# Making half of the next slot but one's keys ahead of the scores

## The chip, the cores and the metric

One core of a Trainium2 chip runs the whole kernel in one launch. The metric is the device time of an execution, in microseconds (us).

## The reference

Four transformer blocks of different kinds run over 32 sequences of 128 tokens, 256 features and 16 heads of 16. The cut below keeps what the changed code computes: the projections of queries and keys, the scores and the softmax.

```python
# block 0: one 16x16 matrix for all heads; keys and values from ctx, queries from x
v = value.reshape(B, -1, HEADS, HEAD_DIM) @ wv
k = key.reshape(B, -1, HEADS, HEAD_DIM) @ wk
q = query.reshape(B, -1, HEADS, HEAD_DIM) @ wq
scores = einsum('bqhd,bkhd->bhqk', q, k)
out = einsum('bhqk,bkhd->bqhd', softmax(scores / 16), v) @ w_out + b_out
x = layernorm(out + query); x = layernorm(relu(x @ w_ff1 + b_ff1) @ w_ff2 + b_ff2 + x)
# block 1: cross attention with 256x256 projections, keys from ctx, then layernorm
# block 2: causal self attention (keys from x), cross attention (keys from ctx),
#          then a mixture of 8 experts, 2 for each token
x = layernorm(x + attn(x, x, x, causal=True))
x = layernorm(x + attn(x, ctx, ctx, causal=False))
x = layernorm(x + moe(x))
# block 3: window attention with one key head, a gate and an RMS norm
```

## The kernel before

The program has three parts in time. In the attention part the four attentions of blocks 0 to 2 (called layers 0 to 3 in the code) run for all sequences. The expert part and the combine part, with block 3's attention, follow it. The change lies in the attention part alone.

The attention part is a line of *slots*. One slot is one attention of one sequence. Four sequences make a round (`NS` = 4), and a round has 16 slots (`TPI`): `tau` 0 to 3 are layer 0 of its four sequences, 4 to 7 layer 1, 8 to 11 layer 2 (the causal self attention, with its keys from `xT`), 12 to 15 layer 3 (keys from `cT`). Eight rounds give 128 slots, written out in order, so that each engine runs one fixed list of instructions and waits on semaphores. There is no planner; the order in `run` of each engine is the schedule.

In slot `tau` an engine works on several slots at once: `now` is slot `tau`, `nxt` the next one, `nn` the next but one, `prev` the one before, `ff` the one two before, `rk_` three before. Slots with `tau` 3 to 6 carry the feed-forward layer of block 0 and are the heavy ones (`ff_behind`); the twelve others are light. PE does this in a light slot, in this order:

- `scores(now)`: approximate scores in bf16 into the banks `ps_scores` (L826 or L833 for the masks, L859 for the products). It waits until the four exponentials of the slot before have read these banks (`probs_ready`).
- `project_qk(nxt)`: the next slot's keys (L773) and queries (L807; layer 0 has both in L802), into `ps_qk`. It waits until VectorE (DVE) has taken the lower halves of the slot before out of that bank (`qk_lo_ready`).
- `router` and `rank` where a slot of layer 3 lies three behind, then `av(prev)` (L924), probabilities times values.
- `maxima_t_apart(now)` (L911): a transpose of the row maxima `mb`, which DVE takes from the scores in one reduction over the four banks (L1555). It waits for these maxima and, in slots with a router, for the router's sum on DVE (L1604, `rt_lg`).
- `xt(nn)`, the transposes of the next but one's input (L712, L727), `fxt(ff, 2)` for layer 0.
- `scores_t(now)`: the exact scores, transposed (L879, L886), after ScalarE (ACT) has copied the transposed maxima to `mT` (L1294). ACT then takes the exponentials (L1301).
- `values(nxt)` (L785, L791) and `wo(prev)` (L937). DVE adds the residual to the latter (L1717) and takes its statistics (L1577 to L1582) before the next maxima.
- `fxt(ff, 3)` if `ff` is of layer 3, which is so at the end of slots 14, 15, 0 and 1: two transposes (L712) that wait until ACT has copied the next slot's values out of the same bank (L1373, `vz_ready`), which it does after the exponentials.
- `ff_hidden(ff)` at the end of slots 2 to 5.

ACT brings queries and keys to SBUF (`qk_evac`, L1287 or L1290, after the normalisation L1314 of the slot two before), DVE takes what the rounding left (`qk_lo`, L1540 or L1543), and GpSimd (POOL) spreads the queries (L2005, L2012).

Each fp32 matmul of this kernel gives two records of a weight load and a matmul in the trace, so that the full keys of a slot are eight records and half of them four.

Of the kernel before, what the change touches and what calls it, by code (L numbers as in the profile page):

```python
# [15 lines left out]
P = 128  # L16
B = 32
D = 256
KC = D // P
# [7 lines left out]
NS = 4  # L27
# [57 lines left out]
def program(nc, a, out, ctx):  # L85
# [9 lines left out]
    def wait(eng, s, value):  # L95

        if isinstance(value, int) and value <= 0:
            return
        eng.wait_ge(s, value)
# [17 lines left out]
    ps_qk = psum("ps_qk", [512])  # L117
# [43 lines left out]
    bd = [cv([P]) for _ in range(3)]  # L161
# [71 lines left out]
    cT = [sb(f"cT{i}", [KC, P]) for i in range(NS)]  # L233
# [115 lines left out]
    xt_sb = sem("xt_sb")  # L349
    ctxt_sb = sem("ctxt_sb")  # L350
# [5 lines left out]
    qk_lo_ready = sem("qk_lo_ready")  # L356
# [349 lines left out]
    def _(pe):  # L706
        mm = nc.tensor.matmul
# [55 lines left out]
        def keys(n, halves=range(KC)):  # L763
            l = n["l"]
            kv = xT[n["s"]] if l == 2 else cT[n["s"]]
            if l == 4:
                wait(pe, ct_loaded[n["s"]], 16 * (n["j"] + 1))
                for c in range(KC):
                    mm(ps_qk[:, D:D + P], w3k[:, c].rearrange("p r d -> p (r d)"), kv[:, c, :], start=c == 0, stop=c == KC - 1)
            else:  # L770
                for o in halves:
                    for c in range(KC):
                        mm(ps_qk[:, D + P * o:D + P * (o + 1)], w_attn[l][1][:, c, P * o:P * (o + 1)],  # L773
                           kv[:, c, :], start=c == 0, stop=c == KC - 1)
# [16 lines left out]
                    last = mm(ps_xv[:, D:2 * D], kv[:, c, :], w_attn[l][2][:, c, :], start=c == 0, stop=c == KC - 1)  # L791
            last.then_inc(v_psum, 1)

        def queries(n):
            l = n["l"]
            src = xT[n["s"]]
            wait(pe, xt_sb, n["t"] + 1)
            if l == 0:
                wait(pe, ctxt_sb, n["j"] * NS + n["s"] + 1)
                for m, (w, x_) in enumerate(((bd[0], src), (bd[1], cT[n["s"]]))):  # L800
                    for c in range(KC):
                        last = mm(ps_qk[:, D * m + P * c:D * m + P * (c + 1)], w, x_[:, c, :], start=True, stop=True)  # L802
            else:
                wq = w3q if l == 4 else w_attn[l][0]
                for o in range(KC):
                    for c in range(KC):
                        last = mm(ps_qk[:, P * o:P * (o + 1)], wq[:, c, P * o:P * (o + 1)], src[:, c, :], start=c == 0, stop=c == KC - 1)  # L807
            last.then_inc(qk_psum, 1)


        def project_qk(n, maxima):

            wait(pe, qk_lo_ready, n["t"])
            wait(pe, mt_sb, maxima)
            if n["l"] == 2:
                wait(pe, xt_sb, n["t"] + 1)
            if n["l"] != 0:
                keys(n)
            queries(n)

        def masked(blocks, strips):

# [117 lines left out]
        def fxt(n, vz_behind):  # L940

            t = n["t"]
            wait(pe, ln_step, 5 * (t + 1))
            if n["l"] == 0 and vz_behind == 2:
                wait(pe, ff_relu_b, n["j"] * NS + n["s"])
            if vz_behind:
                wait(pe, vz_ready, t + vz_behind + 1)
            transposes(ps_xv, xn[n["s"]], fxt_psum)
# [47 lines left out]
        def run(i, tau, t, first, last):  # L996
            at_ = parts(i, tau, first, last)
            now, prev, ff, rk_, nxt, nn = at_(0), at_(-1), at_(-2), at_(-3), at_(1), at_(2)
            ranked = routed(at_, 7)

            u_of = lambda n: n["j"] * 2 * NS + (0 if n["l"] == 0 else NS) + n["s"]
            ff_behind = rk_["ok"] and rk_["l"] == 0

            def w_free():

                wait(pe, ln_step, 5 * (prev["t"] - 1) + 1)
                if ff_behind:
                    wait(pe, ffln_step, 5 * (rk_["j"] * NS + rk_["s"]) + 1)
                if rk_["ok"] and rk_["l"] == 3:
                    wait(pe, rt_lg, rk_["j"] * NS + rk_["s"] + 1)  # L1010
                if ranked:
                    wait(pe, rt2_step, RT2 * ranked["j"] + 2)

            if first and tau == 0:
                pe.wait_ge(ld_const, 16)
                pe.wait_ge(consts_ready, 1)
                xt(now, 0)
                attn_loaded(0)
                queries(now)
                values(now, 1)  # L1020
            now["first_l"] = first and now["s"] == 0
            if now["ok"]:
                scores(now)
            if first and tau == 0:
                xt(nxt, 1)
            if ff_behind:
                ff_output(rk_)
                now["ffwait"] = rk_["j"] * NS + rk_["s"] + 1
                maxima_t(now, t + 1)
                if first and tau == NS + 1:  # L1030

                    attn_loaded(2)
                    attn_loaded(3)
                    wait(pe, o_scaled, prev["t"])
                    for l, n_ in ((2, "L2_xattn_sa_bv"), (3, "L2_xattn_ca_bv")):
                        for c in range(KC):
                            last_ = mm(ps_o[:, 2 * (l - 2):2 * (l - 1), :].rearrange("p a b -> p (a b)"),
                                       col[n_][:, c:c + 1].to_broadcast([P, P]), w_attn[l][3][:, c, :], start=c == 0, stop=c == KC - 1)
                    last_.then_inc(bv_psum, 1)
                    pe.wait_ge(bv_ready, 1)  # L1040
                av(prev)
                if ranked:
                    wait(pe, ffln_step, 5 * (rk_["j"] * NS + rk_["s"]) + 1)
                    rank(ranked, ff["t"])
                if ff["l"] == 0:
                    fxt(ff, 2)
                    scores_t(now)

                    if first and nxt["s"] == 0:
                        attn_loaded(nxt["l"])  # L1050
                    wait(pe, mt_sb, nxt["t"])
                    keys(nxt, (0,))
                    xt(nxt, nxt["t"])
                    keys(nxt, (1,))
                    values(nxt, nxt["t"] + 1)
                    queries(nxt)
                    wo(prev, False, w_free)
                else:
                    scores_t(now)
                    wait(pe, mt_sb, nxt["t"])  # L1060
                    wait(pe, qk_lo_ready, nxt["t"])
                    keys(nxt, (0,))
                    xt(nxt, nxt["t"])
                    keys(nxt, (1,))
                    queries(nxt)
                    values(nxt, nxt["t"] + 1)
                    wo(prev, False, w_free)
                    xt(nn, nn["t"])
            else:
                if nxt["ok"]:  # L1070
                    if first and nxt["s"] == 0:
                        attn_loaded(nxt["l"])
                    project_qk(nxt, now["t"])
                if rk_["ok"] and rk_["l"] == 3:
                    if first and rk_["s"] == 0:
                        pe.wait_ge(ld_router, 16 * 2)
                    router(rk_, u_of(rk_), tail=not ff["ok"])
                if ranked:
                    rank(ranked, ff["t"] if ff["ok"] else NT - 1)
                if prev["ok"]:  # L1080
                    av(prev)
                if now["ok"]:
                    maxima_t_apart(now, w_free)
                if nn["ok"] and nn["l"] != 1:
                    xt(nn, nn["t"] - 1)
                if ff["ok"] and ff["l"] == 0:
                    fxt(ff, 2)
                if now["ok"]:
                    scores_t(now)
                if nxt["ok"]:  # L1090
                    if nxt["l"] == 0 and nn["l"] == 0:
                        wait(pe, ctxt_sb, nn["j"] * NS + nn["s"] + 1)
                    if ff["ok"] and ff["l"] == 0:
                        wait(pe, fxt_sb, u_of(ff) + 1)
                    values(nxt, nn["t"] + 1 if nn["ok"] and nn["l"] != 1 else nxt["t"] + 1)
                if prev["ok"]:
                    wo(prev, first and tau - 1 == 0, w_free)
                if ff["ok"] and ff["l"] == 3:
                    fxt(ff, 3 if nxt["ok"] else 0)
            if ff["ok"] and ff["l"] == 0:  # L1100
                ff_hidden(ff, u_of(ff))
        slots(run, pe)


# [12 lines left out]
        for c in range(KC):  # L1117
            last = mm(ps_o[:, 2:4, :].rearrange("p a b -> p (a b)"), bo3[:, c:c + 1].to_broadcast([P, P]), w3g[:, c, :],
                      start=c == 0, stop=c == KC - 1)
# [1124 lines left out]
```

## Time and profile before

| | |
|---|---|
| median of 3 runs | 2120.31 us (2114.21 to 2120.47) |
| the profiled execution | 2119.0 us, of which its span is 2117.2 us |
| PE matmuls, weight loads | 1943.7 us (92%), 1650.0 us (78%) |
| DVE, ACT, POOL | 1442.9 us (68%), 1213.0 us (57%), 1080.9 us (51%) |
| attention part | from 0 to about 1254 us |

The span runs from the first instruction to the last. Busy shares are means over parts that have different limits; within the attention part the slots that the change touches have to be read one by one. A weight load (PEld) runs ahead of its matmul (PE), so that the start of a load tells when PE's queue got past a wait.

### The profile page before, as it was taken

How to read it: one execution, taken by the hardware profiler on the slowest of the kernel's cores; microseconds unless marked ns; L12 is line 12 of the kernel's file. 1: busy time of each engine (PE TensorE's matmuls, PEld its weight loads, DVE VectorE, ACT ScalarE, POOL GpSimd, SP SyncE). 2: the span in 40 equal slices, each digit the busy share in tenths (PEclk: the TensorE clock that was granted, in tenths of full speed). 3: DMA queues.
4: the chain of work that ended last, by engine and by line, in shares of the span. 5: the costliest groups of instructions: out<-in, count | busy, mean ns of one | idle time of the engine just before them, and what ended most of it. 6: DMA issues, size and time to landing. Idle time of an engine off the chain costs nothing.

```text
span 2117.2 us, 70034 instructions
## 1 busy us (share of the span) xinstructions
PE 1943.7 (92%) x26048; PEld 1650.0 (78%) x26049; DVE 1442.9 (68%) x3384; ACT 1213.0 (57%) x3083; POOL 1080.9 (51%) x1592
## 2 busy tenths in 40 slices
PE   5999998998999999999999986999999997899997
PEld 4877877877877777877777765999999996677775
DVE  4577687687787786786786775444444444788886
ACT  3466466466465565565565553555555553677775
POOL 4455475475465565565564655040224002888884
PEclk9999999999999999999999996999999998899999
DMA  8501001001001001001000404121111112222220
GB/s 194 192 2 41 8 22 40 8 22 41 13 20 44 7 24 41 12 20 39 14 22 9 136 16 145 39 78 40 59 60 59 40 40 63 59 73 64 74 67 23
DMA packets 97247, 104.30 MB, mean 49 GB/s; under 512 B 23936, under 2 KB 88192, under 8 KB 96896
## 3 DMA queue, kind: packets, MB, share of 16 engines
q1 hardware_dynamic: 87936, 75.96, 11.9%
q0 software_dynamic: 8704, 25.19, 3.7%
q8 instruction: 160, 2.62, 0.5%
q14 instruction: 63, 0.52, 0.1%
q10 hardware_dynamic: 384, 0.01, 0.0%
HBM read 64.68 MB, written 36.44 MB: 48 GB/s over the span
## 4 chain that ended last, share of the span: by engine, by line
PE 73%; ACT 8%; DVE 7%; issue 5%; POOL 5%; DMA 1%; DVEq 0%; POOLq 0%; another core or an unknown queue 0%; ACTq 0%
PE ps_scores L1135 11%; PE ps_w L1148 10%; PE ps_scores L879 6%; ACT pt_all L1301 5%; PE ps_o L924 5%; PE ps_qk L807 5%; PE ps_w L971 4%; DVE mb L1555 4%; PE ps_qk L773 4%; PE ps_xv L712 3%; PE ps_w L937 3%; PE ps_qk L958 3%; PE ps_xv L958 3%; PE ps_scores L886 2%; PE ps_xv L791 2%
## 5 line engine op out<-in xcount | busy, mean ns | idle before, releaser
L1555 DVE TENSOR_REDUCE mb<-ps_scores 128x16 bf16<-128x2048 f32 x160 | 365.7, 2286 | 67.1 <-PE ps_scores L859 66.6
L1301 ACT ACTIVATE pt_all<-ps_scores 128x512 f32<-128x512 f32 x512 | 263.8, 603 | 47.3 <-PE ps_scores L886 44.3
L1399 ACT ACTIVATE tiles<-ps_scores,b1s 128x128 f32<-128x128 f32 x568 | 154.7, 384 | 202.8 <-PE ps_scores L1135 181.3
L1135 PEld LDWEIGHTS ps_scores<-tiles,w_now 128*128 128x128 f32 x2272 | 266.0, 193 | 4.8 <-issue 1.8
L1135 PE MATMUL ps_scores<-tiles,w_now 128*128 128x128 f32 x2272 | 266.5, 276 | 1.2 <-DVE tiles L1848 1.2
L2028 POOL TENSOR_TENSOR rstd<-ve,neghalf 128x1 f32<-128x1 f32 x192 | 107.2, 558 | 286.7 <-DVE ve L1581 272.3
L1148 PE MATMUL ps_w<-w_split,g_split 128*128 x1136 | 220.2, 347 | 8.0 <-DVE g_split L1867 5.5
L2005 POOL TENSOR_TENSOR qbd_all<-qT,consts 128x512 fp32r<-128x512 f32 x160 | 166.7, 1042 | 80.6 <-ACT kT L1287 72.0
L2012 POOL TENSOR_TENSOR lower<-lower,consts 128x512 fp32r<-128x512 f32 x160 | 167.0, 1044 | 72.7 <-DVE lower L1543 48.0
L1148 PEld LDWEIGHTS ps_w<-w_split,g_split 128*128 128x128 f32 x1136 | 175.5, 191 | 33.6 <-issue 9.0
L1314 ACT ACTIVATE xn<-yb,nb,rstd 128x256 f32<-128x256 f32 x160 | 95.9, 599 | 151.6 <-POOL nb L2035 148.7
L924 PE MATMUL ps_o<-pt_all,vz 128*32 128x128 f32 x5120 | 174.3, 277 | 0.8 <-DVE arena L1705 0.8
L1858 DVE TENSOR_TENSOR tiles<-ps_w,tiles 128x256 f32<-128x256 f32 x71 | 30.2, 425 | 188.1 <-PE ps_w L1148 188.1
L2118 POOL CAST w_split<-w_raw 128x256 fp32r<-128x256 f32 x64 | 23.7, 415 | 250.2 <-DVE g_split L1867 244.8
L924 PEld LDWEIGHTS ps_o<-pt_all,vz 128*32 128x32 f32 x5120 | 131.0, 110 | 23.7 <-issue 13.8
L2140 POOL DMA_INDIRECT arena<-sorted_y,pidx x64 | 63.8, 998 | 163.2 <-DMA sorted_y<-tiles 148.0
L1391 ACT COPY w_now<-w_experts 128x2048 f32 x72 | 140.1, 1947 | 9.9 <-issue 9.9
L937 PE MATMUL ps_w<-arena,oT 128*128 128x256 f32 x512 | 132.4, 381 | 2.1 <-DVE oT L1572 2.1
L1565 DVE STREAM_TRANSPOSE ps_o<-ps_o 128x512 f32<-128x512 f32 x160 | 116.4, 727 | 26.3 <-PE ps_o L924 23.6
L1272 ACT ACTIVATE xT<-ps_xv,cols_all 128x128 f32<-128x128 f32 x256 | 103.8, 457 | 51.5 <-PE ps_xv L712 48.6
L1717 DVE TENSOR_TENSOR yb<-ps_w,xr 128x256 f32<-128x256 f32 x128 | 54.2, 423 | 96.3 <-PE ps_w L937 95.5
L971 PE MATMUL ps_w<-arena 128*128 128x256 f32 x512 | 119.1, 386 | 0.0
(254 smaller groups left out, 4712.9 us busy)
## 6 DMA issues: line engine op xcount, KB each, us to landing
tiles<-sorted_x SPq DMA_DIRECT2D x72, 128.0 KB, 2.0
sorted_y<-tiles SPq DMA_DIRECT2D x71, 128.0 KB, 1.7
w_experts<-in_L_xattn_e_w SPq DMA_DIRECT2D x8, 1024.0 KB, 10.2
w_raw<-in_L_xattn_e_w POOLq DMA_DIRECT2D x8, 1024.0 KB
sorted_x<-zeros SPq DMA_DIRECT2D x8, 640.0 KB
ct_scratch<-cT SPq DMA_DIRECT2D x32, 128.0 KB, 1.8
x_scratch<-x2b_all SPq DMA_DIRECT2D x32, 128.0 KB, 1.7
arena<-x_scratch SPq DMA_DIRECT2D x32, 128.0 KB
```

The source lines that it names most:

```text
L879: mm(ps_s[:, g, PAIR * P * c:PAIR * P * (c + 1)], k_[at_strip, kc, :].bitcast(F32R), q_[at_strip, c].rearrange("p e q -> p (e q)").bitcast ...
L924: last = mm(ps_o[32 * q:32 * q + 32, 2 * par + c, :], vz[p][:, h].rearrange("p a d -> p (a d)"), pt[:, SLOTS * q + PAIR * c + par, :], sta ...
L937: last = mm(ps_w[:, 0:D], oT[:, c, :], w[:, c, :], start=c == 0, stop=c == KC - 1)
L971: last = mm(ps_w[:, 0:D], hT[:, j, :], w_ff2[:, j, :], start=j == 0, stop=j == FC - 1)
L1135: last = mm(ps_s[:, 2 * par + j // 4, P * (j % 4):P * (j % 4 + 1)], w1_now[:, par, c, P * j:P * (j + 1)], xgT[par][:, c, :], start=c == 0, ...
L1148: return mm(ps_w[:, 0:n], g_split[:, g_, j, :].bitcast(F32R), w2_split[:, bass.ds(odd * (2 * FC * D) + j * 2 * D, n)].bitcast(F32R), start ...
L1301: nc.scalar.activation(pt[:, 4 * g:4 * g + 4, :].rearrange("p h q -> p (h q)"), ps_s[:, g, :], ACT.Exp, bias=bias, scale=LAYER[l]["scale"] ...
L1391: nc.scalar.copy(w1_now[:, par].rearrange("p c n -> p (c n)"), w1f[:, bass.ds(e * (KC * FF), KC * FF)]).then_inc(w1_copied, 1)
L1399: last = nc.scalar.activation(gT[:, j, :], ps_s[:, 2 * par + j // 4, P * (j % 4):P * (j % 4 + 1)], ACT.Gelu, bias=b1s[par][:, j:j + 1])
L1555: V.tensor_reduce(mb[:].rearrange("p (g r) -> p g r", g=BANKS)[:, :, 0:SLOTS], ps_s[:].rearrange("p g (h k) -> p g h k", h=SLOTS), AX_X, A ...
L2005: G.tensor_tensor(qbd[p].bitcast(F32R), qT[:].unsqueeze(2).to_broadcast([P, KC, PAIR, P]), hmask.unsqueeze(1).unsqueeze(3).to_broadcast([P ...
L2012: G.tensor_tensor(qbd_lo.bitcast(F32R), qT_lo.unsqueeze(2).to_broadcast([P, KC, PAIR, P]), hmask.unsqueeze(1).unsqueeze(3).to_broadcast([P ...
```

## The change

A new function `keys_head(nn)` is called at the end of a light slot, behind `wo` and behind `fxt(ff, 3)` where there is one, and so ahead of the next slot's `scores`. It makes the first half of the keys of the next slot but one (two of four matmuls; for layer 0 both of the block matmuls, which are all the keys) into `ps_qk`, after waiting for `qk_lo_ready` of the slot between, and for `ctxt_sb` (layer 0) or `xt_sb` (layer 2). `project_qk`, behind the scores, then makes only the other half and the queries, or in layer 0 the queries alone. The call stands at the end of `tau` 7 to 15, 0 and 1, so that the slots with a shorter projection are 8 to 15, 0 (not the first), 1 and 2. Layer 1 has no head.

```diff
--- before.py
+++ after.py
@@ -791,13 +791,25 @@
                     last = mm(ps_xv[:, D:2 * D], kv[:, c, :], w_attn[l][2][:, c, :], start=c == 0, stop=c == KC - 1)
             last.then_inc(v_psum, 1)
 
-        def queries(n):
+        def keys_head(n):
+
+            wait(pe, qk_lo_ready, n["t"])
+            if n["l"] == 0:
+                wait(pe, ctxt_sb, n["j"] * NS + n["s"] + 1)
+                for c in range(KC):
+                    mm(ps_qk[:, D + P * c:D + P * (c + 1)], bd[1], cT[n["s"]][:, c, :], start=True, stop=True)
+            else:
+                if n["l"] == 2:
+                    wait(pe, xt_sb, n["t"] + 1)
+                keys(n, (0,))
+
+        def queries(n, keys_too=True):
             l = n["l"]
             src = xT[n["s"]]
             wait(pe, xt_sb, n["t"] + 1)
             if l == 0:
                 wait(pe, ctxt_sb, n["j"] * NS + n["s"] + 1)
-                for m, (w, x_) in enumerate(((bd[0], src), (bd[1], cT[n["s"]]))):
+                for m, (w, x_) in enumerate(((bd[0], src), (bd[1], cT[n["s"]]))[:2 if keys_too else 1]):
                     for c in range(KC):
                         last = mm(ps_qk[:, D * m + P * c:D * m + P * (c + 1)], w, x_[:, c, :], start=True, stop=True)
             else:
@@ -808,15 +820,15 @@
             last.then_inc(qk_psum, 1)
 
 
-        def project_qk(n, maxima):
+        def project_qk(n, maxima, headed=False):
 
             wait(pe, qk_lo_ready, n["t"])
             wait(pe, mt_sb, maxima)
             if n["l"] == 2:
                 wait(pe, xt_sb, n["t"] + 1)
             if n["l"] != 0:
-                keys(n)
-            queries(n)
+                keys(n, (1,) if headed else range(KC))
+            queries(n, not headed)
 
         def masked(blocks, strips):
 
@@ -1070,7 +1082,7 @@
                 if nxt["ok"]:
                     if first and nxt["s"] == 0:
                         attn_loaded(nxt["l"])
-                    project_qk(nxt, now["t"])
+                    project_qk(nxt, now["t"], headed=tau >= 2 * NS or 0 < tau < NS - 1 or (tau == 0 and not first))
                 if rk_["ok"] and rk_["l"] == 3:
                     if first and rk_["s"] == 0:
                         pe.wait_ge(ld_router, 16 * 2)
@@ -1097,6 +1109,8 @@
                     wo(prev, first and tau - 1 == 0, w_free)
                 if ff["ok"] and ff["l"] == 3:
                     fxt(ff, 3 if nxt["ok"] else 0)
+                if nn["ok"] and (tau >= 2 * NS - 1 or tau < NS - 2):
+                    keys_head(nn)
             if ff["ok"] and ff["l"] == 0:
                 ff_hidden(ff, u_of(ff))
         slots(run, pe)
```

## Rows read from the trace of the kernel before

**Rows 1.** Windows, busy us (instructions) of each engine, granted clock, DMA share, GB/s.

```profile
181.00:1254.00 1073.00, 1000.04 (x15257) 829.23 (x15256) 808.75 (x1986) 618.72 (x1563) 628.06 (x893) 1.00 0.09 29
```

**Rows 2.** Waits: who waited for whom, us in total, times, longest us.

```profile
DVE mb L1555 <- PE ps_scores L859: 66.6, 58, 5.9
```

**Rows 3.** Chain that ended last, in order of time: start us, us, what.

```profile
773.52 1.09 PE ps_qk L773 x8
```

**Rows 4.** Timeline, weight loads, slot 9 of round 5: start us, us, [idle before].

```profile
740.82 0.84 PEld L937 LDWEIGHTS ps_w<-arena,oT 128*128 128x128 f32 x4
...
742.34 0.26 PEld L826 LDWEIGHTS ps_scores<-ident_b,route_all 32*128 32x128 bf16 x16 [0.68 <-issue]
...
742.93 0.97 PEld L773 LDWEIGHTS ps_qk<-xT,arena 128*128 128x128 f32 x8
...
743.82 0.97 PEld L807 LDWEIGHTS ps_qk<-xT,arena 128*128 128x128 f32 x8
...
744.91 0.81 PEld L924 LDWEIGHTS ps_o<-pt_all,vz 128*32 128x32 f32 x32
...
745.92 0.10 PEld L911 LDWEIGHTS ps_w<-ident_b,mb 128*128 128x128 bf16 x1 [0.20 <-issue]
```

**Rows 5.** Timeline of the other engines, the same slot.

```profile
742.10 0.42 DVE L1717 TENSOR_TENSOR yb<-ps_w,xr 128x256 f32<-128x256 f32 x1 [0.85 <-PE ps_w L937]
...
742.59 0.41 PE L859 MATMUL ps_scores<-kT,qbd_all 32*128 32x128 bf16 x16
...
743.37 2.28 DVE L1555 TENSOR_REDUCE mb<-ps_scores 128x16 bf16<-128x2048 f32 x1
...
745.56 0.62 ACT L1290 ACTIVATE kT<-ps_qk,cols_all 128x128 fp32r<-128x128 f32 x2
...
746.19 0.27 ACT L1294 COPY mT<-ps_w 128x128 bf16<-128x128 bf16 x1
```

**Rows 6.** Timeline of slot 13, round 5: maxima and their transpose.

```profile
774.11 2.28 DVE L1555 TENSOR_REDUCE mb<-ps_scores 128x16 bf16<-128x2048 f32 x1
...
776.44 0.10 PEld L911 LDWEIGHTS ps_w<-ident_b,mb 128*128 128x128 bf16 x1 [0.20 <-DVE mb L1555]
```

**Rows 7.** Timeline from slot 15 of round 5 to slot 0 of round 6.

```profile
793.82 0.41 DVE L1540 TENSOR_TENSOR lower<-ps_qk,kT 128x256 fp32r<-128x256 f32 x1
...
795.59 0.40 ACT L1373 COPY vz<-ps_xv 128x256 f32<-128x256 f32 x1
...
796.10 0.20 PEld L712 LDWEIGHTS ps_xv<-consts,xn 128*128 128x128 f32 x2 [1.36 <-DVE st L1577]
...
796.47 0.10 PEld L833 LDWEIGHTS ps_scores<-kmask,ecol_b 32*128 32x128 bf16 x4 [0.17 <-issue]
...
797.15 2.29 DVE L1555 TENSOR_REDUCE mb<-ps_scores 128x16 bf16<-128x2048 f32 x1 [0.62 <-PE ps_scores L859]
...
799.36 0.16 DVE L1604 TENSOR_TENSOR route_all<-ps_w,rb 128x8 f32<-128x8 f32 x1
...
799.63 0.10 PEld L911 LDWEIGHTS ps_w<-ident_b,mb 128*128 128x128 bf16 x1 [0.35 <-DVE mb L1555]
```

**Rows 8.** Timeline of slot 15, round 5: scores and maxima.

```profile
788.65 0.41 PE L859 MATMUL ps_scores<-kT,qbd_all 32*128 32x128 bf16 x16
...
789.11 2.29 DVE L1555 TENSOR_REDUCE mb<-ps_scores 128x16 bf16<-128x2048 f32 x1
```

**Rows 9.** Timeline of slot 15, last round, which has no next slot.

```profile
1251.72 2.29 DVE L1555 TENSOR_REDUCE mb<-ps_scores 128x16 bf16<-128x2048 f32 x1
...
1252.77 0.81 PEld L924 LDWEIGHTS ps_o<-pt_all,vz 128*32 128x32 f32 x32
...
1254.20 0.10 PEld L911 LDWEIGHTS ps_w<-ident_b,mb 128*128 128x128 bf16 x1 [0.62 <-DVE mb L1555]
```

**Rows 10.** Timeline of slot 2, first round.

```profile
40.88 2.29 DVE L1555 TENSOR_REDUCE mb<-ps_scores 128x16 bf16<-128x2048 f32 x1 [0.37 <-PE ps_scores L859]
...
43.23 0.10 PEld L911 LDWEIGHTS ps_w<-ident_b,mb 128*128 128x128 bf16 x1 [0.57 <-DVE mb L1555]
```

## The prediction

> **What bounds the kernel now.** I read the stretches first, to find the part that the change touches. From 181 to 1254 us, seven of the eight rounds of the attention part, PE is busy 1000 of 1073 us, at a granted clock of 1.00, the 2.4 GHz level [rows 1]. That says little, since PE's program fills waits for other engines with work that is not urgent. So the second view is the waits: the row maxima on DVE (L1555) waited 66.6 us for the scores, in 58 slots [rows 2]. In those slots whatever is put ahead of the scores on PE is late for DVE. The third view is the chain: it draws slot 13 through the scores, then the 1.09 us of keys [rows 3], the queries and the product with the values. By it, half of the keys taken out from behind the scores would be worth about half a microsecond in each light slot. I don't take that at its word, since the chain names one of two releasers that may come together. So I went through the timelines of the light slots, engine by engine.
>
> A slot has two joints. At the first, the scores begin: PE must be free and ACT's four exponentials done. At the second, maxima_t (L911) begins: PE must be through keys, queries and av, and DVE through the maxima. The change moves 0.44 us of PE work from behind the first joint to ahead of it. It gains where PE is last at the second joint, and costs where PE is last at the first and DVE is waiting.
>
> *Slots 8 to 11* (32 in all; slot 9 stands for them). PE's loads stop after wo at 741.66 and the scores' masks load at 742.34, 0.68 us later [rows 4]; the exponentials hold them. The scores end at 743.00, but DVE is busy with the sums and statistics that follow wo, and starts the maxima at 743.37 without idling: 0.37 us of cover [rows 5]. The maxima end at 745.65. PE loads its last weights of av by 745.72 and maxima_t at 745.92 [rows 4]. So here PE is last, by a little.
>
> *Slots 12 to 14* (24; slot 13 stands for them). The maxima end at 774.11 + 2.28 = 776.39 and maxima_t loads at 776.44, 0.05 later [rows 6]. How soon can it follow? In slot 2 of the first round PE idled 0.57 us for this and loaded at 43.23, 0.06 after the end of the maxima at 43.17 [rows 10]. That is the least that a row shows, so DVE is last in slots 12 to 14, with nothing to give.
>
> *Slots 15, 0, 1 and 2* (28 behind the change; slot 0 stands for them). Here a second set of transposes, fxt, stands at the end of the slot before. It waits for ACT to copy vz, which ends at 795.99, and loads at 796.10; the scores' first weights load 0.37 after it. DVE has then idled 0.62 us for the scores and begins at 797.15 [rows 7]. In slot 15 DVE is ready just as the scores end: 788.65 + 0.41 = 789.06, the maxima at 789.11 [rows 8]. At the second joint maxima_t waits for the maxima (end 799.44) and for the router's sum behind them on DVE (799.52), and loads at 799.63, 0.19 after the maxima [rows 7]. That this is DVE and not PE is shown by slot 15 of the last round, which has no keys or queries: PE idles 0.62, and maxima_t still loads 0.19 after the end of the maxima (1254.01, 1254.20) [rows 9]. Less work behind the scores buys nothing there.
>
> **The change part by part.** *What moves.* Eight records of the full keys take 743.82 - 742.93 = 0.89 us, 0.11 each [rows 4]; half of the keys is four records, 0.44 us. In layer 0 the two block matmuls that are moved are all the keys, and also four records. No DMA, no ACT, DVE or POOL instruction moves. There are 11 heads a round, less the last two of the last round, where no slot follows: 86. By place: 32 ahead of the scores of slots 8 to 11, 24 ahead of 12 to 14, 28 behind fxt, and 2 in the first round, where nothing of layer 3 is there for fxt.
>
> *The new wait.* The head waits until DVE has taken the lower halves out of ps_qk (qk_lo), and everything behind it on PE, the next scores first, would wait too. In slot 15 qk_lo ends at 794.23, ahead of even fxt's load at 796.10 [rows 7], so I cost it at nothing but the time that PE takes to step over satisfied waits; if that cover were gone, the lateness would go straight to the scores.
>
> *Slots 8 to 11.* The four records meet a gap of 0.68 on the load side; with a stepping gap they need about 0.6. The scores start at best at once, at worst 0.3 late, and the 0.37 of DVE's cover takes either [rows 4, 5]. Behind the scores PE has 0.44 less and reaches maxima_t 0.15 to 0.4 sooner. DVE permits 745.65 + 0.06, so 0.21 of that; ACT permits less, since the copy of mT follows the end of kT's evacuation (745.56 + 0.62) within 0.01 [rows 5], and that evacuation waits for the normalisation, not for PE. Bounds 0 and 0.21 a slot; I take 0.1, as ACT's record is the nearer one: 32 x 0.1 = 3.2 us gained, ends 0 and 6.7.
>
> *Slots 12 to 14.* DVE stays last at the second joint, and the cover at the first is wider. Nothing gained, nothing lost: 0.
>
> *The 28 slots behind fxt.* The scores come later by the four records and by what the waits add. Stepping from fxt to the scores cost PE 0.17 [rows 7]. If that hides under the head, the delay is 0.44 - 0.17 = 0.27; if it is paid twice, ahead of the head and behind it, 0.44 + 0.17 = 0.61. I take 0.45: paid once, as today, since both sets of waits lie on the same sequencer. All of it reaches the maxima, the second joint, scores_t, the exponentials and the next slot: 28 x 0.45 = 12.6 us, ends 7.6 and 17.1. The Trainium skill ("TensorE: Matmul & The Clock Gate", Back-to-back issue gap) states about 81 ns for a load and matmul of 128 columns in a stream; by it the head would be an estimated 0.32 us, this term 9 us and the sum about 2125. This trace has 0.11 us a record in just these matmuls, which decides.
>
> *The two heads of the first round* lie in a start-up slot that waits for loads: within 0.4 us either way, taken as 0.
>
> Sum: 2119.0 (the profiled execution: 2117.2 of span and 1.8 around it) - 3.2 + 0 + 12.6 = 2128.4, so **2128 us**. The median of the runs is 2120.31, 0.06% above the profiled time, and one run was 2114.21; on the median the sum would be 2129.7. Its own ends are 2119.0 - 6.7 + 7.6 = 2119.9 and 2119.0 + 17.1 = 2136.1.
>
> **The rivals.** About 0.3%, 6.4 us, is what a measurement here can tell from no change.
>
> *A, faster: PE is last at the second joint, as the chain draws it.* Then slots 8 to 14 gain about 0.44 - 0.11 = 0.33 each (one record's time off for a later start of the scores), 56 x 0.33 = 18.5 us, against the 12.6 lost behind fxt: 2113. If it held behind fxt as well, the head would be paid back within the slot there, and the time would be about 2101. For it: the chain of waits, and 0.20 of idle before L911 in slots 9 and 13 alike [rows 3, 4, 6]. Against it: 0.05 and 0.06 from the maxima to maxima_t [rows 6, 10]. It decides from 0.34 us a slot on, where 56 slots outweigh 12.6 + 6.4. The Trainium skill ("Perfetto Trace Analysis", Optimization Strategy) points the same way: take the most contended engine, find its gaps and what blocks it. The engine would be PE, and the change fills gaps of it.
>
> *B, no change: behind fxt PE holds the second joint.* The 0.35 us of idle before L911 [rows 7] would be PE's own stepping over its waits; the delay at the scores is then repaid by the shorter projection, and only the 3.2 us are left: 2116. Against it stands the last round's slot 15 [rows 9].
>
> *C, slower still: the cover of slots 8 to 11 breaks.* If the head and its waits cost 0.61 and only 0.1 of the gap can be used for them, the scores are 0.5 late against 0.37: 32 x 0.13 = 4.2 us lost instead of 3.2 gained, with 17.1 behind fxt: 2140.
>
> **How the numbers follow.** The forecast has 0.72: in 0.60 it ends more than 6.4 us up, in 0.12 its low end keeps it within. A has 0.12, of which 0.08 faster and 0.04 within. B has 0.10, within. C has 0.06, slower. So faster 0.08, within 0.26, slower 0.66. The range runs from 2114, which takes in B and the smaller half of A, to 2137, the forecast's upper end; it leaves out A's faster part and C, about 1.4 in 10.
>
> **What would show it.** Right: the maxima's waits for the scores grow from 66.6 to about 79 us; slots 0, 1 and 2 are each about 0.45 longer from maxima_t to maxima_t, slots 12 to 14 keep their length to 0.05, and PE idles longer before L911 there. The head's four records take 0.44. Wrong: slots 12 to 14 get shorter (A), or the slots behind fxt keep their length though their scores are later (B).

## The result, and the profile after

The changed kernel takes 2127.69 us (median of 20 runs, 2119.94 to 2141.97), the kernel before beside it 2119.34 (20 runs, 2114.21 to 2127.23): ratio 1.0041, 95% interval 1.0029 to 1.0052. It is slower by 8.4 us. The profiled execution has a span of 2129.1 us, against 2117.2. The code has moved: L859 is now L871, L911 is L923, L1555 is L1569, and the moved matmuls have L773 (layers 2 and 3) or L800 (layer 0).

The windows over the same seven rounds, columns as in [rows 1]:

```profile
181.00:1265.00 1084.00, 1003.98 (x15263) 838.39 (x15266) 805.31 (x1990) 616.64 (x1566) 626.82 (x894) 1.00 0.09 29
```

PE is busy 1004 us, against 1000, at the same granted clock of 1.00. The ends of the windows are chosen by hand; from the exponentials of the first round's last slot to those of the last round's last slot the traces have 1087.7 us, against 1078.8: 8.9 us longer. The waits (us in total, times, longest) say who idles for it; the third line is the second one's counterpart in the trace of before:

```profile
DVE mb L1569 <- PE ps_scores L871: 78.0, 65, 4.8
PEld ps_w L923 <- DVE mb L1569: 51.9, 94, 1.0
PEld ps_w L911 <- DVE mb L1555: 22.2, 78, 1.7
```

The maxima wait 78.0 us for the scores instead of 66.6 [rows 2]; the forecast was about 79. And PE waits longer for the maxima ahead of their transpose, 51.9 us instead of 22.2: the moved work has left a hole there.

The length of a slot, taken in the timeline from the start of the exponentials of the slot before to the start of its own, in us, as a median over the rounds from the second on (slot 15: the first seven):

| slot | 0 | 1 | 2 | 8 | 9 | 10 | 11 | 12, 13 | 14 | 15 |
|---|---|---|---|---|---|---|---|---|---|---|
| before | 8.04 | 8.40 | 8.17 | 7.79 | 7.79 | 7.79 | 7.79 | 7.38 | 7.56 | 7.83 |
| after | 8.49 | 8.85 | 8.62 | 7.77 | 7.65 | 7.65 | 7.65 | 7.38 | 7.56 | 8.27 |

Slots 3 to 7 are unchanged. The three places of the forecast, in the timeline of the changed kernel (start us, us, idle before). First slot 9 of round 5, beside [rows 4, 5]:

```profile
747.12 0.84 PEld L949 LDWEIGHTS ps_w<-arena,oT 128*128 128x128 f32 x4
747.98 0.63 PEld L773 LDWEIGHTS ps_qk<-xT,arena 128*128 128x128 f32 x4
748.73 0.23 PEld L838 LDWEIGHTS ps_scores<-ident_b,route_all 32*128 32x128 bf16 x16
...
749.67 2.28 DVE L1569 TENSOR_REDUCE mb<-ps_scores 128x16 bf16<-128x2048 f32 x1
...
750.83 0.81 PEld L936 LDWEIGHTS ps_o<-pt_all,vz 128*32 128x32 f32 x32
...
752.00 0.10 PEld L923 LDWEIGHTS ps_w<-ident_b,mb 128*128 128x128 bf16 x1 [0.36 <-DVE mb L1569]
...
752.34 0.28 ACT L1308 COPY mT<-ps_w 128x128 bf16<-128x128 bf16 x1
```

The head (L773, four records) lies in the gap behind wo. DVE starts the maxima without idling, so the cover holds. At the second joint DVE is now last: the maxima end at 751.95 and the transpose loads at 752.00, with PE idle for 0.36. Second, slot 13 of round 5, beside [rows 6]:

```profile
778.30 0.63 PEld L773 LDWEIGHTS ps_qk<-cT,arena 128*128 128x128 f32 x4
...
779.98 2.28 DVE L1569 TENSOR_REDUCE mb<-ps_scores 128x16 bf16<-128x2048 f32 x1
...
782.32 0.10 PEld L923 LDWEIGHTS ps_w<-ident_b,mb 128*128 128x128 bf16 x1 [0.58 <-DVE mb L1569]
```

From the end of the maxima (782.26) to the transpose are 0.06 us, as before. What changed is PE's idle time ahead of it, 0.20 before and 0.58 now: the 0.4 us taken out of the slot have become idle time. The chain, which drew this stretch through the scores and the keys [rows 3], now draws it through DVE:

```profile
778.71 0.43 DVE yb L1731
...
780.07 2.21 DVE mb L1569
782.27 0.05 issue
782.32 0.23 PE ps_w L923
```

Third, slot 15 of round 5 and slot 0 of round 6, behind fxt, beside [rows 7, 8]:

```profile
795.43 2.29 DVE L1569 TENSOR_REDUCE mb<-ps_scores 128x16 bf16<-128x2048 f32 x1 [0.43 <-PE ps_scores L871]
...
802.43 0.20 PEld L712 LDWEIGHTS ps_xv<-consts,xn 128*128 128x128 f32 x2 [1.36 <-DVE st L1591]
803.24 0.10 PEld L845 LDWEIGHTS ps_scores<-kmask,ecol_b 32*128 32x128 bf16 x4
...
803.92 2.29 DVE L1569 TENSOR_REDUCE mb<-ps_scores 128x16 bf16<-128x2048 f32 x1 [1.07 <-PE ps_scores L871]
...
806.40 0.10 PEld L923 LDWEIGHTS ps_w<-ident_b,mb 128*128 128x128 bf16 x1 [0.81 <-DVE mb L1569]
```

DVE idled 0.62 for slot 0's scores [rows 7] and idles 1.07 now; in slot 15 it went from nothing to 0.43. From fxt's load to the scores' first load the time grew from 0.37 to 0.81, by 0.44: the time of the four records. From the end of the maxima (806.21) to the transpose are 0.19 us, as before: nothing is paid back.

### The profile page after: what moved, and what is told of

Read it like the earlier page. It is cut to its first block, busy times and chain, and to the rows that moved or that the text cites. A ratio compares the mean times of both kernels' runs of the same rounds, so it can differ in the third digit from the quotient of the medians.

```text
span 2129.1 us, 70088 instructions
## 1 busy us (share of the span) xinstructions
PE 1951.0 (92%) x26048; PEld 1663.8 (78%) x26049; DVE 1439.1 (68%) x3384; ACT 1209.1 (57%) x3083; POOL 1078.2 (51%) x1592
## 3 DMA queue, kind: packets, MB, share of 16 engines
q1 hardware_dynamic: 87936, 75.96, 11.6%
## 4 chain that ended last, share of the span: by engine, by line
PE 65%; DVE 14%; POOL 8%; issue 7%; ACT 4%; DMA 0%; DVEq 0%; POOLq 0%; another core or an unknown queue 0%; SPq 0%; ACTq 0%
PE ps_scores L1149 12%; PE ps_w L1162 10%; DVE mb L1569 9%; PE ps_scores L891 6%; PE ps_w L949 5%; PE ps_w L983 4%; PE ps_xv L712 3%; PE ps_xv L791 3%; PE ps_qk L819 3%; PE ps_qk L970 3%; PE ps_xv L970 3%; POOL sorted_x L2062 2%; PE ps_o L936 2%; PE ps_scores L898 2%; PE ps_qk L773 1%
## 5 line engine op out<-in xcount | busy, mean ns | idle before, releaser
L1569 DVE TENSOR_REDUCE mb<-ps_scores 128x16 bf16<-128x2048 f32 x160 | 365.5, 2285 | 78.3 <-PE ps_scores L871 78.0
L936 PEld LDWEIGHTS ps_o<-pt_all,vz 128*32 128x32 f32 x5120 | 130.4, 110 | 23.5 <-issue 13.6
```

What stands on the lines that cost most here:

```text
L936: last = mm(ps_o[32 * q:32 * q + 32, 2 * par + c, :], vz[p][:, h].rearrange("p a d -> p (a d)"), pt[:, SLOTS * q + PAIR * c + par, :], sta ...
L1569: V.tensor_reduce(mb[:].rearrange("p (g r) -> p g r", g=BANKS)[:, :, 0:SLOTS], ps_s[:].rearrange("p g (h k) -> p g h k", h=SLOTS), AX_X, A ...
```

## The experiments

Each kernel is compared with the kernel before on the same chip; the medians of that kernel differ by chip (2119 to 2130 us), which the part on the scatters explains at most in part. A ratio with its interval is worked out from the runs and is not the quotient of the two medians; the two can differ by a few us.

**One part of the change alone.** First only the heads ahead of slots 8 to 14, which have cover, then only those behind fxt.

```diff
 # e1
-if nn["ok"] and (tau >= 2 * NS - 1 or tau < NS - 2):
+if nn["ok"] and 2 * NS - 1 <= tau < TPI - 2:
 # e2
+if nn["ok"] and (tau >= TPI - 2 or tau < NS - 2):
```

(and `headed` to match).

> Heads only ahead of the scores of slots 8 to 14 (56 of the 86), none behind fxt. Theory (DVE and ACT are last at the second joint): about 0.1 us gained in each of 32 slots, nothing in 24, so about 3.3 us below before (0.16%), and the slots 15, 0, 1, 2 as long as before (7.83, 8.04, 8.40, 8.18 us from exponentials to exponentials). Rival A (PE is last there): 0.33 in each of 56 slots, 18 us below before, slots 12 to 14 shorter by 0.33.

> The other part alone: heads only at the end of slots 14, 15, 0 and 1, 28 of them behind fxt. Theory: 0.45 us lost in each, 12.6 us above before (0.6%); slots 8 to 14 as before (7.79 and 7.38). Rival B (the shorter projection pays the head back): within 2 us of before.

The first took 2118.84 us against 2129.87 (ratio 0.9948, 0.9935 to 0.9961), the second 2142.39 (1.0067, 1.0051 to 1.0082), +12.5 us. In e1 slots 15, 0, 1 and 2 are 7.83, 8.05, 8.40 and 8.17, as before, and slots 9 to 11 are 7.65. In e2 the four are 8.28, 8.49, 8.84 and 8.62. So the whole loss lies behind fxt, and by the lengths of the slots its size is that of the forecast. The gain, 11 us where 3.3 were expected, is too large: slots 8 to 11 give 3.5 us of it in rounds 1 to 7 of e1's trace. The rest is taken up below.

**The same heads ahead of fxt.** The call is moved up by one line; every head is kept.

```diff
+if nn["ok"] and (tau >= 2 * NS - 1 or tau < NS - 2):
+    keys_head(nn)
 if ff["ok"] and ff["l"] == 3:
     fxt(ff, 3 if nxt["ok"] else 0)
-if nn["ok"] and (tau >= 2 * NS - 1 or tau < NS - 2):
-    keys_head(nn)
```

> All 86 heads, but the one call moved ahead of fxt, into the time in which PE waits for the copy of vz (0.95 to 1.7 us on the load side). Theory: it is the place that costs, not the head; fxt and the scores start when they did, slots 15, 0, 1, 2 are as long as before, and the whole is about 3.3 us below before, as with the hidden heads alone. Rival: the head or its waits cost wherever they stand (the bank, the weight loads): then the four slots are longer than before by 0.2 to 0.45 and the time stays above before by 3 to 9 us.

2117.65 us against 2129.87: ratio 0.9940, 0.9924 to 0.9957. The timeline from slot 15 of round 5 to slot 0 of round 6:

```profile
794.77 0.63 PEld L800 LDWEIGHTS ps_qk<-cT,arena 128*128 128x128 f32 x4
...
796.11 0.20 PEld L712 LDWEIGHTS ps_xv<-consts,xn 128*128 128x128 f32 x2 [0.71 <-DVE st L1591]
...
797.16 2.29 DVE L1569 TENSOR_REDUCE mb<-ps_scores 128x16 bf16<-128x2048 f32 x1 [0.62 <-PE ps_scores L871]
```

Here the head (L800) fills part of the 1.36 us for which PE idles ahead of fxt, fxt is where it was, and DVE's wait is 0.62 again, as in [rows 7]. Slots 15, 0, 1 and 2 are back at 7.83, 8.05, 8.40 and 8.17. It is the place that costs, not the head.

**Half of the keys left out altogether.** This tests rivals A and B: if PE were last at the second joint, taking the work away would show.

```diff
-if nn["ok"] and (tau >= 2 * NS - 1 or tau < NS - 2):
-    keys_head(nn)
```

> The projection makes only the other half of the keys, as after the change, but no head is made at all: half of the keys of 86 slots (all of them in layer 0) is left out, and what stood in the bank is used. PE has 0.44 us less in 86 slots, 38 us in all. Theory: what PE is spared behind the scores is worth nothing in slots 12 to 15, 0, 1 and 2, and about 0.1 in slots 8 to 11: 3 to 4 us below before. Rivals A and B (PE is last at the second joint): 18 us below before where A holds alone, 30 us and more where B holds too.

2123.12 us against 2129.87: ratio 0.9958, 0.9942 to 0.9974. 86 heads of 0.44 us, 38 us of PE work, are gone, and 7 us come back. Slot 13 of round 5:

```profile
773.54 0.26 PEld L871 LDWEIGHTS ps_scores<-kT,qbd_all 32*128 32x128 bf16 x16 [0.68 <-issue]
...
774.57 2.28 DVE L1567 TENSOR_REDUCE mb<-ps_scores 128x16 bf16<-128x2048 f32 x1
...
776.91 0.10 PEld L923 LDWEIGHTS ps_w<-ident_b,mb 128*128 128x128 bf16 x1 [0.65 <-DVE mb L1567]
```

The maxima end at 776.85 and the transpose loads 0.06 later; PE idles 0.65 there. Slots 12 to 14 keep 7.38, 7.38 and 7.56, and slots 15, 0, 1 and 2 their old length. Less PE work behind the scores buys nothing in any of them.

**Layer 3's fxt behind the scores.** If lateness of the scores is what these slots pay for, taking fxt itself out from ahead of them must gain. The call goes from the end of a slot to behind the next slot's scores; once with the change (e7), once on the kernel before, with no head (e8). In the same set, e5: the head of layers 2 and 3 makes all the keys, 0.89 us. And e9, the kernel before again, for its trace on this chip.

```diff
 # e7, e8
-if ff["ok"] and ff["l"] == 3:
-    fxt(ff, 3 if nxt["ok"] else 0)
 ...
 if now["ok"]:
     scores(now)
+if rk_["ok"] and rk_["l"] == 3:
+    fxt(rk_, 3 if now["ok"] else 0)
 # e5
-keys(n, (0,))
+keys(n, range(KC) if n["l"] in (2, 3) else (0,))
```

(and in e5 the projection makes no keys where there was a head).

> All heads, and fxt of layer 3 moved behind the next slot's scores, so that in slots 15, 0, 1 and 2 neither the copy of vz nor fxt stands ahead of the scores. Theory (whatever stands ahead of the scores there is on the path): the scores follow the exponentials (0.15 us after their end) and the head (0.44), which fit into PE's gap of 0.6 to 0.9; against before, slots 0, 1 and 2 get 0.5 to 0.8 shorter until DVE's statistics (ready 0.62, 0.97, 0.97 earlier than the scores today) hold the maxima, slot 15 stays: 21 slots by 0.5 to 0.9 and 3.4 for the others, 14 to 22 us below before. Rival: fxt, now behind the scores, delays ACT's evacuations and the router, and the slots keep their length: within 5 us of before.

> The kernel before with fxt of layer 3 moved behind the next slot's scores, and no head. Theory: the same gain in slots 0, 1 and 2 as with the heads, without the 3.4 us of slots 8 to 11: 11 to 19 us below before. Rival: as for the one with heads, within 5 us of before.

> The heads of layers 2 and 3 make all of the keys (0.89 us in place of 0.44), the projection behind the scores only the queries; layer 0's heads as after the change. It asks how much DVE's cover in slots 8 to 14 bears. After the change the maxima start 0.29 us after the end of the scores in slots 8 to 11 and 0.52 in slots 12 to 14. Theory: 0.44 more in front makes the scores 0.2 late in slots 8 to 11 (32 slots, 5 us), nothing in slots 12 to 14: 5 us above the changed kernel, about 14 above before, slots 8 to 11 at 7.8 to 7.9 us, slots 12 to 14 at 7.38 as before. Rival A (PE is last at the second joint, and gains with every record moved): slots 12 to 14 shorter, and the time below the changed kernel's.

> The kernel before, profiled on the chip of this call. On the chip of the first four experiments the kernel before ran about 10 us longer than its own median elsewhere, and of the experiments there only the one without heads in slots 8 to 11 shows ACT starting the exponentials half a microsecond late in slot 10 of most rounds. Theory one (chance of the chip): this profile shows no such slots and 2115 to 2125 us. Theory two (the period of 7.79 us in slots 8 to 11 brings it about on some chips): on a chip where the kernel before takes about 2130, its slots 9 to 11 show the lateness.

Kernel before on this chip: 2126.81 us. e7: 2103.82 (ratio 0.9892, 0.9871 to 0.9912), the fastest kernel of this study. e8: 2117.26 (0.9953, 0.9936 to 0.9970). e5: 2131.08 (1.0022, 1.0008 to 1.0036). e9: one run of 2121.66. Slot 0 of round 6 in e7:

```profile
787.69 0.63 PEld L800 LDWEIGHTS ps_qk<-cT,arena 128*128 128x128 f32 x4
788.76 0.13 PEld L845 LDWEIGHTS ps_scores<-kmask,ecol_b 32*128 32x128 bf16 x4 [0.44 <-issue]
...
789.35 0.20 PEld L712 LDWEIGHTS ps_xv<-consts,xn 128*128 128x128 f32 x2
789.47 2.29 DVE L1569 TENSOR_REDUCE mb<-ps_scores 128x16 bf16<-128x2048 f32 x1
...
792.24 0.10 PEld L923 LDWEIGHTS ps_w<-ident_b,mb 128*128 128x128 bf16 x1 [0.20 <-issue]
```

The maxima start without any wait, and the head is now free even here. At the second joint PE is last for the first time in such a slot: the maxima end at 791.76, the transpose loads 0.48 later. Slots 0, 1, 2 and 15 are 7.50, 7.85, 7.85 and 7.74: 0.54, 0.55, 0.32 and 0.08 less than before, 10.5 us over seven rounds, in e8 as well. For the three slots 0.5 to 0.8 had been expected; slot 2 falls short, and e8's 9.6 us lie below the 11 to 19 of its text. In e5 slots 9 and 11 are at 7.77 instead of 7.65: a head of 0.89 us is longer than the gap of 0.68, and its gain is gone. Its total, 4.3 us above the kernel before, is far from the 14 of its text; why is taken up in the part on why the prediction was right.

**The scatters of GpSimd.** e9's trace, the same code as before, has slot 10 of five rounds 0.5 us longer than the 7.79 of before, two slots 11 behind them 0.2, and in round 4 slots 9, 10 and 11 by 0.5, 2.3 and 1.6; 7.3 us in all. e2, e5 and e8, which have full keys behind the scores of slots 8 to 11 or a full head, show it too. The profiled run of before doesn't, nor do the kernels with half heads there, but for one: in round 8 of e1 slots 9 and 10 take 13.5 and 11.0 us. In slots 7 to 10 of each round GpSimd issues two scatters of the rows, L2048. Slot 10 of round 5 in a further trace of the kernel before (e12):

```profile
755.89 0.39 PE L886 MATMUL ps_scores<-mT,ecol_b 32*128 32x128 bf16 x16
...
756.26 1.05 POOL L2048 DMA_INDIRECT sorted_x<-x2b_all,posu  x1 [0.17 <-issue]
...
756.84 1.58 ACT L1301 ACTIVATE pt_all<-ps_scores 128x512 f32<-128x512 f32 x3 [1.19 <-PE ps_scores L886]
```

The scatter starts 0.37 us behind the first matmul of the pattern term, and the exponentials 0.95 behind it, though the matmuls that they wait for are over after 0.39. In the changed kernel the two numbers are 0.53 and 0.43. So e11 lets the scatter wait until the scores are complete, e13 does the same on e8, and e10 is the changed kernel again:

```diff
 # e11 on the kernel before, e13 on e8
+if now["ok"]:
+    wait(pool, st_ready, 4 * now["t"] + 4)
 scatter(routed(at_, 8 + s), s)
```

> The kernel before, with one wait more on GpSimd: the scatter of a slot 8 to 11 starts only when the scores of that slot are complete. Theory of the early scatter: where the first scatter starts less than about 0.4 us behind the first matmul of the pattern term, ScalarE learns 0.5 us late that the scores are there. Then no slot 10 or 11 is late here: 7.79 us each in all rounds, exponentials 0.43 us behind that matmul, and 2114 to 2120 us, 0 to 6 below the kernel before on the same chip, as that one is late or not. Rival, that the scatters' transfers or ScalarE itself make the lateness: slot 10 stays at 8.3 to 8.5 us in six rounds, and the time is that of the kernel before. Second rival, that the wait makes GpSimd late by its 0.1 to 0.3 us and the rows behind it pay: slots 8 to 11 at 7.9 to 8.1, 4 to 8 us above the kernel before.

> The kernel before with layer 3's transposes behind the next slot's scores and with the same wait ahead of the scatters; no head. By the theory of the early scatter no slot 10 is late, so that against e7_scores_first only the heads' own gain in slots 9 to 11 is missing: 0.14 x 21 = 3 us, 2105 to 2109 us. By its rival, 2112 to 2117, as e8_scores_first_no_head.

> The changed kernel again, on the chip of the three kernels below. By the terms of the forecast it stands 9.4 us above a kernel before in which no slot is late (2128 against 2118), and only 3 to 5 us above one in which slot 10 of six rounds is 0.6 to 0.7 us late (the same code of before has shown both). In its own slots 8 to 11 the first scatter should start 0.52 to 0.62 us behind the first matmul of the pattern term, and the exponentials 0.43 us behind it, in every round.

> The kernel before unchanged, for its trace on this chip. By the theory of the early scatter each slot 10 or 11 in which the scatter starts under 0.4 us behind the first matmul of the pattern term has its exponentials 0.86 to 0.96 us behind it, and each other slot 0.43 us; 2117 us if none is late, 2120 to 2127 if slot 10 is late in six rounds.

(These texts name the scatters' slots by the number in the code's loop; they are issued in slots 7 to 10.) Kernel before on this chip: 2121.28 us. e11: 2120.48 (ratio 0.9984, 0.9964 to 1.0004). e13: 2109.68 (0.9933, 0.9907 to 0.9959). e10: 2129.84 (1.0025, 1.0005 to 1.0045). e12: 2118.67, with slot 10 of six rounds 0.55 to 0.58 us late, 3.4 us in all. Its text had 2120 to 2127 for that case: this late execution is no longer than the profiled one of before, 2119.0, which has no late slot 10. Slot 10 of round 5 in e11:

```profile
754.57 0.40 PE L886 MATMUL ps_scores<-mT,ecol_b 32*128 32x128 bf16 x16
...
755.00 2.06 ACT L1301 ACTIVATE pt_all<-ps_scores 128x512 f32<-128x512 f32 x4 [0.78 <-PE ps_scores L886]
...
755.36 1.05 POOL L2048 DMA_INDIRECT sorted_x<-x2b_all,posu  x1 [0.43 <-PE ps_scores L886]
```

The scatter now starts 0.79 behind the first matmul, and the exponentials 0.43, in all rounds, and in e13 too: the lateness is gone, as the theory says. But GpSimd is later by the wait, and slots 8 to 11 are 7.95, 7.90, 7.91 and 7.91 instead of 7.79, as the second rival says. The 3.6 us that this costs over seven rounds take back the 3.4.

## Why the prediction was right

**The loss behind fxt.** Forecast 0.45 in each of 28 slots, 12.6 us. Measured 0.45 in each of slots 0, 1, 2 and 15, 12.6 us; e2, which has this part alone, is 12.5 us slower by the medians. The step "waits paid once" was right: the delay is the four records' 0.44. By the Trainium skill ("TensorE: Matmul & The Clock Gate", Back-to-back issue gap) it would have been an estimated 0.32; the trace doesn't bear that out for these matmuls. e3 shows that the order decides, e7 and e8 that fxt, too, costs time while it stands ahead of the scores.

**The gain in slots 8 to 11.** Forecast 0.1 each; measured 0.02 in slot 8 and 0.14 in the other three from round 2 on, and 0.22 to 0.24 in the four slots of round 1, 4.0 us in all instead of 3.2. At the joint it stops because DVE becomes last: 0.05 or 0.06 from maxima to transpose in all 32. ACT takes part of it back, as the forecast had it: in slot 8 of round 5 the transpose loads at 744.23, but mT is copied at 744.70, 0.47 later, and in slot 9 0.34 later, where both had 0.27 before. The cover of 0.37 held (rival C falls).

**Slots 12 to 14.** Forecast 0, measured 0, and 0 again with the work left out (e4), so rivals A and B fall. The rule named in A (the Trainium skill, "Perfetto Trace Analysis", Optimization Strategy) sends one to the gaps of the most contended engine; here filling those ahead of slots 12 to 14 gave nothing, and removing 38 us of that engine's work gave 7, of which the slots' lengths show 4, in slots 8 to 11.

**The sum.** By slots, 12.6 - 4.0 = 8.6 us against the forecast's 9.4 and the measured 8.4. The mechanism and the size of each part are borne out by the slots; that the total fits to 1 us is in part luck, since traces of one kernel differ by several us, as the next paragraph shows.

**What the forecast didn't have.** The half heads also bring the scores of slot 10 clear of the scatter, in rounds 2 to 7 of every trace that has them. How much that is worth depends on the run that they are compared with: the same code of before had 0, 7.3 and 3.4 us of this lateness in three traces. The table sets the sum of the slots' changes, without and with this term (that of the kernel's own trace less that of the kernel before traced on the same chip), beside the measured change, in us:

| | by slots | with the term | medians | interval of the ratio |
|---|---|---|---|---|
| e7 | -14.1 | -21.4 | -23.0 | -27.4 to -18.7 |
| e8 | -10.5 | -14.9 | -9.6 | -13.6 to -6.4 |
| e5 | 12.3 | 6.6 | 4.3 | 1.7 to 7.7 |
| e10 | 9.0 | 5.7 | 8.6 | 1.1 to 9.6 |
| e11 | 3.6 | 0.2 | -0.8 | -7.6 to 0.8 |
| e13 | -6.9 | -10.3 | -11.6 | -19.7 to -8.7 |

With the term five of six lie in the interval, without it two (e8 and e10), and e8 fits worse with it. It comes from one execution of each kernel, while the medians are over many: e9, with 7.3 us of lateness, ran 5 us below the median of its chip. The rest of the program varies as well; from the exponentials of round 8's slot 15 to the end are 860.2 us in the trace of before, 855.4 in e9's and 867.8 in e3's. So the term is there in the traces, but that it makes up the differences between medians is argued and not shown. For e1, e3 and e4 it would explain the excess of 3 to 8 us over the 4.0 of the slots, since e2 has 9.6 us of such lateness on that chip, but the kernel before wasn't traced there.

## What to carry to other kernels

Work moved out of one wait arrives in another: for each place, ask which engine is last at the joint behind it and which at the joint ahead, and measure the idle time of both from the timeline, since the chain names only one of two that come close together. Here it drew slot 13 through PE, and half of that work left out changed nothing (e4). An engine that is 93% busy need not be the bound; leave part of its work out before it is rearranged. Where filler work and urgent work stand behind the same late event, put the urgent work first: that order gained 10.5 us by the slots here, 9.6 by the medians (e8), with no work removed.

## What was not expected of the hardware

Where GpSimd's first scatter of a slot starts 0.27 to 0.38 us behind the first of the 16 matmuls that complete the scores, ScalarE starts on them 0.86 to 0.96 us behind that matmul, 0.56 to 0.60 us after the scatter's start. From 0.40 us on it starts at 0.43, as in slots with no scatter. At 0.38 to 0.41 its first exponential is often on time and a later one late: the four then take 2.09 to 2.13 us instead of 2.06. Of the 30 late slots 10 in rounds 2 to 7 of e2, e5, e8, e9 and e12, 27 fit this; in the other three the scatter came 0.06 to 0.08 us ahead of the matmul and the exponentials 2.7 to 2.8 us behind it, and so in the two slots of e1's round 8 (scatter 0.04 behind and 0.48 ahead, exponentials 2.84 and 2.51 behind). No slot is late in rounds 2 to 7 of the kernels where the scatter is 0.5 us behind or more. In slot 8 of round 8 of e2, e3 and e10 something else stops PE itself for 2.1 to 2.5 us in the middle of the 16 matmuls; no run shows what. The second scatter of a slot, 1.36 to 1.44 us after the first and in the middle of the exponentials, delays nothing where the first does not.

e11 and e13, which move the scatter's start and have no late slot, against e12 and e8 with six each, point to the early start as the cause. It is one trace of each, and the trace of before has no late slot either, but in it the scatter is at 0.40 or more. What in the scatter holds ScalarE back, its semaphores or something else, no run here shows; and why the same code has the scatter of slot 10 at 0.40 to 0.43 in one trace and at 0.27 to 0.37 in others wasn't found.
